# First uses of GpSimd and ScalarE operations on spare tiles, and a quarter of sample zero's statistics moved

**Profile.** One profiled execution on the slowest core, in us unless ns is written; L12 is line 12 of the kernel. 1 busy time (PEld: TensorE's weight loads), 2 busy tenths in 40 slices (PEclk: granted clock), 3 DMA queues, 4 the chain that ended last, 5 costly groups with the idle time before them and its releaser, 6 DMA issues. The chain is left out here.

```text
span 4658.3 us, 121171 instructions
## 1 busy us (share of the span) xinstructions
PE 4319.9 (93%) x40114; PEld 2689.2 (58%) x40114; DVE 2766.9 (59%) x4426; ACT 3312.9 (71%) x6225; POOL 1800.2 (39%) x2099
## 2 busy tenths in 40 slices
PE   4999999999999999999999999999678877999998
PEld 2545554454545555554454545445477777888887
DVE  4555555555555555555555555555589975565555
ACT  3878888787878878788787888778578876333333
POOL 4465564555555555554545556455300000000000
PEclk9999999999999999999999999999899999999999
DMA  5877777786778777777786777778799978999999
GB/s 143 199 175 180 186 195 174 174 197 170 184 182 193 178 179 185 184 188 181 176 199 167 187 186 189 172 174 196 242 367 342 340 277 347 390 404 400 394 401 381
DMA packets 676835, 1092.21 MB, mean 234 GB/s; under 512 B 117520, under 2 KB 548400, under 8 KB 616560
## 3 DMA queue, kind: packets, MB, share of 16 engines
q1 hardware_dynamic: 675952, 1090.82, 81.4%
q10 hardware_dynamic: 768, 0.26, 0.0%
HBM read 763.44 MB, written 327.43 MB: 234 GB/s over the span
## 5 line engine op out<-in xcount | busy, mean ns | idle before, releaser
L370 PE MATMUL bank<-ring_B,w_now 128*64 128x512 f16 (+1 forms) x14283 | 3112.1, 379 | 93.2 <-DVE w_now L580 47.0
L370 PE MATMUL bank<-ring_A,w_now 128*64 128x512 f16 (+1 forms) x14283 | 3112.2, 379 | 0.0
L370 PEld LDWEIGHTS bank<-ring_B,w_now 128*64 128x64 f16 x14283 | 1557.3, 110 | 1531.8 <-issue 55.9
L370 PEld LDWEIGHTS bank<-ring_A,w_now 128*64 128x64 f16 x14283 | 1558.5, 110 | 41.3
L593 DVE SCALAR_TENSOR_TENSOR ring_A<-bank,ring_A 128x512 f16<-128x512 f32 (+1 forms) x1027 | 697.7, 679 | 1193.3 <-ACT ring_A L438 1160.9
L308 ACT COPY ring_B<-ring_A 64x516 f32<-64x516 f32 x1590 | 988.2, 621 | 533.8 <-DVE ring_A L593 421.6
L310 ACT COPY ring_B<-ring_A 64x516 f32<-64x516 f32 x1059 | 658.5, 622 | 12.3
L438 ACT ACTIVATE ring_A<-bank 128x512 f16<-128x512 f32 (+1 forms) x1027 | 600.6, 585 | 48.3 <-PE bank L370 30.4
L743 POOL TENSOR_TENSOR ring_A<-xn,ring_A 128x512 f16<-128x512 f32 x515 | 581.5, 1129 | 94.6 <-POOL xn L741 93.8
L1414 PE MATMUL i_ob<-i_back,i_u 128*128 128x256 f32 x2048 | 530.3, 381 | 13.8 <-ACT i_u L1440 11.0
L1469 DVE SCALAR_TENSOR_TENSOR i_ot<-i_ob,i_bias_bc,i_xt 128x512 f32<-128x512 f32 x512 | 362.8, 747 | 299.4 <-DMA i_xt<-x 204.3
(11 more groups left out here) (160 smaller groups left out, 4470.7 us busy)
## 6 DMA issues: line engine op xcount, KB each, us to landing
f_xt<-x SPq DMA_DIRECT2D x128, 1024.0 KB, 7.3
i_xt<-x SPq DMA_DIRECT2D x128, 1024.0 KB, 16.5
out<-i_ot SPq DMA_DIRECT2D x128, 1024.0 KB, 14.1
st_in_A<-in_x SPq DMA_DIRECT2D x65, 1024.0 KB, 7.4
st_in_B<-in_x SPq DMA_DIRECT2D x65, 1024.0 KB, 7.7
x_in_A<-in_x SPq DMA_DIRECT2D x324, 192.0 KB, 3.9
res_A<-in_x SPq DMA_DIRECT2D x324, 192.0 KB, 5.1
res_B<-in_x SPq DMA_DIRECT2D x324, 192.0 KB, 5.0
```

The source lines that it names most:

```text
L370: last = nc.tensor.matmul(dst[64 * half:64 * half + 64, 0:nb * IMG], w_now[n][:, w, 64 * dx:64 * dx + 64], r[side][:, kind, s0:s0 + nb, dx ...
```

**Old kernel.**

| what | value |
|---|---|
| time, median of 3 runs (lowest to highest) | 4654.69 us (4652.49 to 4656.88) |
| span of the profiled execution (its own time is not listed apart from those three) | 4658.3 us |
| TensorE busy over the span, mostly the convolution line L370 | 4319.9 us, 93% |
| TensorE busy, 71 to 300 us and 300 to 560 us | 218.58 of 229, 250.95 of 260 us |
| first issue of a quarter of `first` by SyncE | 3.44 us |
| two MODIFY_POOL_CONFIG on GpSimd's queue at the all-reduce L689 | 3.6 and 3.7 us |
| the all-reduce L689 itself, 0.38 us long | starts at 12.67 us |
| two MODIFY_POOL_CONFIG on GpSimd's queue at L698 | both at 49.9 us |
| first convolution matmul (L370) | starts at 71.42 us |

**Reference program.**

```python
def _gn(v, G=16, eps=1e-5):
    g = v.reshape(B_, G, C_ // G, H_, W_)
    m = jnp.mean(g, axis=(2, 3, 4), keepdims=True)
    s = jnp.var(g, axis=(2, 3, 4), keepdims=True)
    return ((g - m) / jnp.sqrt(s + eps)).reshape(v.shape)

def _L0_conv_ref(x, w_c1, w_c2, weight1, weight2, weight3):
    gap = x.mean(axis=(2, 3))
    h = jax.nn.relu(gap @ w_c1.T)
    coeff = (h @ w_c2.T).reshape(B, OUT_CH, E)
    coeff = jax.nn.softmax(coeff / TEMPERATURE, axis=2)
    w1 = assemble(weight1)      # sum over the E experts, weighted by coeff
    w2 = assemble(weight2)
    w3 = assemble(weight3)
    out = _dyn_conv(x, w1)      # 3x3, padding 1, one set of weights per sample
    out = _dyn_conv(out, w2)
    out = _dyn_conv(out, w3)
    return out

x = x + _L0_conv_ref(_gn(x), L0_conv_w_c1, L0_conv_w_c2, L0_conv_weight1, L0_conv_weight2, L0_conv_weight3)
x = x + _L1_conv_ref(_gn(x), L1_conv_weight, L1_conv_bias)
```

**Change tried.** GpSimd makes an all-reduce on a spare tile ahead of everything else, and a `tensor_scalar` on spare tiles once the rings are zeroed. ScalarE makes a square root on a spare tile while it would wait for the maximum, and an exponential on it after the real square root. VectorE makes eight of the 32 statistics of sample zero ahead of its wait for the norms; the 16 between the transposes are now numbers 8 to 23, and eight are left behind them.

```diff
+        spare_sum = sb("spare_sum", [P, 3])
+        spare_max = sb("spare_max", [P, 3])
+        spare_exp = sb("spare_exp", [P, 3])
...
         act.wait_ge(sq_done, n + 1)
+            nc.scalar.activation(spare_exp[:], sumsq[:], ACT.Sqrt).then_inc(sq_done, 1)
+            act.wait_ge(sq_done, 4)
             act.wait_ge(mx_done, 1)
             nc.scalar.activation(norms[:], maxsq[:], ACT.Sqrt).then_inc(ach, 1)
             act.wait_ge(zeroed, 1)
+            act.wait_ge(ach, 1)
+            nc.scalar.activation(spare_exp[:], norms[:], ACT.Exp, scale=0.0).then_inc(ach, 1)
...
+            EARLY = 8
+            for k in range(EARLY):
+                first_stats(k)
             dve.wait_ge(ach, 1)
...
             for k in range(18):
                 if k >= 2:
-                    first_stats(k - 2)
+                    first_stats(EARLY + k - 2)
...
-            for k in range(16, 32):
+            for k in range(EARLY + 16, 32):
                 ins = first_stats(k)
...
         def _(pool):
+            nc.gpsimd.memset(spare_sum[:], 0.0).then_inc(rings_zeroed, 1)
+            pool.wait_ge(rings_zeroed, 1)
+            nc.gpsimd.partition_all_reduce(spare_max[:], spare_sum[:], P, bass.bass_isa.ReduceOp.max).then_inc(rings_zeroed, 1)
+            pool.wait_ge(rings_zeroed, 2)
             for n in range(3):
                 for r in ring[n].values():
                     last = nc.gpsimd.memset(r[:].rearrange("p d a b -> p (d a b)").bitcast(f32), 0.0)
...
             last.then_inc(rings_zeroed, 1)
-            pool.wait_ge(rings_zeroed, 1)
+            pool.wait_ge(rings_zeroed, 3)
+            nc.gpsimd.tensor_scalar(spare_max[:], spare_sum[:], 1.0, 0.0, ALU.mult, ALU.add).then_inc(rings_zeroed, 1)
+            pool.wait_ge(rings_zeroed, 4)
             pool.wait_ge(ex_done, 18)
```

More of the change, by code:

```diff
@@ L495, in _, with first_stats @@
             nc.vector.memset(dev[:, 0:1], 0.0).then_inc(zeroed, 1)
+            def first_stats(k):
+                if k % 8 == 0:
+                    dve.wait_ge(first_in[k // 8], 16)
+                return nc.vector.bn_stats(bn0[:, k, :], first[:, k // 4, (k % 4) * 512:(k % 4 + 1) * 512])
+            EARLY = 8
+            for k in range(EARLY):
+                first_stats(k)
             dve.wait_ge(ach, 1)
@@ L502, in _ @@
             link(nc.vector.tensor_scalar(alpha[:], alpha[:], WSCALE, None, ALU.mult))
[L504 to L508, removed]
             for k in range(18):
```

**Effect.** The edit hardly moved the run time (-0.22%).

The changed kernel takes 4640.65 us (median of 18 runs, 4628.74 to 4650.64) against 4652.23 us for the kernel before (18 runs, 4637.23 to 4661.43). The ratio is 0.9978, 95% interval 0.9968 to 0.9987: 11.6 us by the medians, and 6 to 15 us by the interval. In a second comparison it gave 4634.63 (12 runs) against 4648.04 us (23 runs), ratio 0.9977 (0.9967 to 0.9987). Single runs of one kernel lie up to 24 us apart in the first comparison, more than the change is worth, so the place of the gain is read from the traces and its size at the end from many runs.

The account below looks back on a forecast made before the run. The opening chain before the first convolution was taken to add directly to the time, TensorE being 95% busy afterwards: -7.5 - 1.3 - 4.8 + 0.6 = -13.0 us, from 4654.7 to 4641.7 us, expected between 4635 and 4650.

Parts of the forecast that it names:

- GpSimd, forecast 7.5 us: Before the normalisation's first tensor_scalar: getting it ready after the all-reduce is paid by the spare one while idle; 7.5 us saved.
- The exponential's table load: On the chain ahead of the first convolution: the 1.28 us load at 62.78 us leaves it; 1.3 us saved.
- The statistics: The last 16 of sample zero take 9.59 us; eight move ahead of the norms, ending near 17.9: 4.8 us less.
- The scales: Scale at L498, held by ring memsets: last memset ends near 19 instead of 18.38, so transposes start 0.6 us later.
- the earlier table load of the square root: Ahead of the scales: moving this 1.28 us load earlier gains nothing, since the memsets still hold the scale.
- The memsets hold the first scale: Scale at L498 lasts 3.73 us, ending at 18.40; it seems held by GpSimd's ring memsets, the last ending at 18.38.
- The opening passes to the end: From the first convolution at 71.42 us TensorE is 95% busy; opening savings reach the end almost whole, once: 13.0 us.
- The way to a slower kernel: First quarter landing last holds scales until 34 us; with GpSimd's 7.5 kept, 4664 us. Slower by over 0.2%: chance 0.04.

**Why the prediction was right, and where it missed.**

The main cause of the measured gain (ratio 0.9978, 4652.23 to 4640.65 us) is a shorter opening: the first convolution starts at 56.87 instead of 71.42 us, and the largest part of these 14.55 us is a preparation of GpSimd, called its reload here, that has left the chain. In the kernel before, GpSimd's first tensor_scalar of the normalisation started 7.81 us after its input; now it starts 0.28 us after it. With only the spare tensor_scalar moved ahead of the all-reduces the wait was back, 8.15 and 7.20 us in two traces, and the first convolution started at 64.09 and 62.71 us. Timed side by side, that kernel took 4647.39 us and the changed one 4634.63 (by the means 7.7 us apart, uncertain by 6).

That the forecast of 4641.7 us lies 1 us from the measured 4640.65 is in part luck. It started from 4654.7 us for the kernel before, whose median over 18 runs is 4652.23, and took off 13.0 us where the times show 11.6; the two differences nearly cancel, and both are smaller than the spread of single runs. The interval of the ratio, 0.9968 to 0.9987, also lies on both sides of 0.998, so a gain is shown, but not that it is over 0.2%.

**GpSimd, forecast 7.5 us, measured 7.53.** The prediction read "issue" idle behind two configuration commands as the cost of getting the operation ready after the all-reduce. That holds, with one correction: the commands are no sign of the cost by themselves. The same operation as the first of the program started 0.3 us after its input, with two such commands ahead of it, and the first one behind an all-reduce paid in all eleven traces. The Trainium skill, page "GPSIMD Engine Reference", section "2.1 Instruction dispatch", says that the configuration command fetches code for these cores at run time and that the first call afterwards pays about 6 us that no profile row shows. The traces agree in kind, and in size only near the start: between the second command and the operation lay 6.1 to 6.7 us in the first 8 us of a run (six traces with an early all-reduce), 6.8 to 7.8 us after 43 us (five traces), and 10.2 to 11.8 us between 16 and 30 us (six traces). In this case 6 to 12 us are to be reckoned with.

**The exponential's table load, forecast 1.3, measured 1.34.** The load stands behind the square root now, where ScalarE has nothing to do.

**The statistics, forecast 4.8, measured 4.75.** Eight of the last 16 moved to the front. They fit ahead of the scales of the norms because the first 2 MB quarter lands at 12.44 us, as its shortest landing said (13 had been reckoned). They end there at 17.29 us, 0.6 us behind the last memset (16.67), so in the changed kernel it is they and not the memsets that the first scale waits for. With none made early the scales were complete 1.0 us earlier, at 17.15 us, and the first convolution came at 60.59 us instead of 56.87.

**The scales, forecast 0.6 us later, measured 1.05 us earlier.** This is the step that failed. In the kernel before the scales wait for GpSimd's memsets, and the prediction said that the early all-reduce's preparation lasts as long as the 9 us seen before (3.6 to 12.67 us), so that the memsets behind it end near 19 us. But during 3.9 of those 9 us the all-reduce's input was not there yet (the squares end at 7.48 us), so they were no measure of the preparation alone; how they divide, no run shows. With its input there from the start the all-reduce began at 7.84 us, the real one at 10.98 instead of 13.3, and the last memset ended at 16.67 instead of 19. Without the early all-reduce the scales were complete at 19.15 us and the first convolution started at 57.9. The term is 1.65 us off and of the wrong sign, small beside the sum. That the earlier table load of the square root gains nothing held by the rows: the norms were ready at 11.65 us, and the scale that reads them began at 17.20.

**The memsets hold the first scale: right for the kernel before.** There it lasted 3.73 us and ended at 18.40, with the last memset (18.38). In the changed kernel without its early statistics the 128x3 scale lasted 5.00 us, from 11.35 us to the end of the last memset (16.33); with the early statistics in front it came behind the memsets and took 0.15 us. The eight statistics themselves ran beside the memsets in 4.85 us, as fast as without them (4.84 us). The Trainium skill, page "SBUF — State Buffer", section "Who interferes with whom", says that a VectorE operation such as tensor_scalar may need a port pair that it shares with GpSimd, and that the one that comes second waits until it is free. The trace agrees as far as the end times go, but the scale was held across the starts of three memsets, not of one alone.

**The opening passes to the end: right in the main, open by some microseconds.** The sum forecast was 13.0 us, the traces have 14.55 at the first convolution and 14.6 at the statistics of sample 1, and the times have 11.6 and, in a second comparison, 13.4 us by the medians (10.2 and 10.7 by the ratios). A kernel whose opening was 58.8 us longer than the changed one's took about 63 us more (ratios 1.0113 and 0.9978 to the kernel before, uncertain by 9 us), so no large share of a shift is taken back. But all five comparisons with the kernel before came out worse than the shift of the first convolution in the traces: by 4 us for the change, both times; by 5 us with the reload back in the opening; by 8 us with the long opening; and by 9 us with the spare tensor_scalar alone, where the first convolution came 7.1 us earlier and the time did not fall (ratio 1.0005, 0.9992 to 1.0019). Each of these is uncertain by 4 to 8 us, and they share some of their runs, but the sign is always the same. Half a microsecond of this is the kernel before's own opening, which was at its longest in the trace used. The rest does not grow with the shift, and the traces do not show where it is: from sample 1 to the end three traces of the kernel before have 4413.9 to 4420.2 us and eight of kernels with another opening 4403.9 to 4416.4. Whether some 4 of the 14.55 us are given back stays open.

**The way to a slower kernel** was a first quarter that lands last, at 25.6 us after its issue, with the reload not removed. Neither happened: it landed at 12.44 us and the reload went.

**What to carry to other kernels.**

Read "issue" idle time of GpSimd together with the configuration commands on its queue and with what ran before them. In this case an all-reduce over partitions cost twice, 6 to 7 us to get to it where its input was ready, and 7 to 12 us to get back to a tensor_scalar. A spare tensor_scalar hid the way back when it stood behind the last all-reduce, and did not when it stood ahead of both. Where an opening is a chain over engines, put each term beside the row that ends it, and split an idle time into waiting for input and preparation before moving it elsewhere. A gain of 0.2 to 0.3% in a kernel whose runs spread by 0.5% is read at the first point where the chain is over, and its passage to the end is tested with a much larger shift, timed beside both kernels: here the long opening was not timed beside the changed kernel, and the kernel before moved by 5 us from one comparison to the next.

**What was not expected of the hardware.**

GpSimd's reload has no fixed length: 6.1 to 6.7 us from command to operation in the first 8 us of a run, 6.8 to 7.8 us after 43 us, and 10.2 to 11.8 us between 16 and 30 us. That the code is fetched beside the DMA transfers and slowed by them is a guess, and the rates do not bear it out simply. During the changed kernel's reload of 11.8 us the transfers ran at 352 GB/s, and during one of 10.2 us, in the kernel with no early statistics, at 380 GB/s; but the reload of 6.7 us at the start ran beside 290 GB/s and one of 7.8 us after 43 us beside 249 GB/s. What sets the length stays open.

The memsets behind an all-reduce needed no reload: they started at 12.93 us in the kernel before, before the all-reduce's 0.38 us were over. Nor did a second all-reduce with only memsets between it and the first: it started at 10.98 us in the changed kernel, right behind the memset (9.61 us, 1.39 us long).
